# Score turns by row-tile pairs of heads, with the first set's units right behind the first stage

### What does this kernel compute?

```python
x = x + 0.5 * ffn(layernorm(x))      # 16 experts of 64, top 2, and a shared one of 256
q, k, v = heads(xn @ Wq + bq), heads(xn @ Wk + bk), heads(xn @ Wv + bv)   # H = 16, HS = 8
scores = einsum('bhqd,bhkd->bhqk', q, k) / SCALE
scores = where(causal_mask, -1e12, scores)
attn = einsum('bhqk,bhkd->bhqd', softmax(scores), v)
x = x + attn @ Wm + bm
x = x + 0.5 * ffn(layernorm(x))
```

### What does the change do?

- The stacks have 6 products of parts (48 rows) instead of 9, and 64 rows a head: two heads lie in one tile, one on partitions 0 to 63 and one on 64 to 127. A turn takes a pair of heads: two matmuls on different row halves of the array, into two banks, and one reduction by VectorE over both. A set has 24 such turns.
- The causal mask is added by TensorE: four small matmuls (identity halves by mask halves) in every diagonal turn. VectorE's fused add-and-maximum with its accumulator read becomes a plain maximum.
- The units of a set take the heads in the order 0, 2, 1, 3, so that neighbours use different row halves.
- The rows of both stacks are put in order by the stores (12 a chunk), pads included, and each stack is loaded by one DMA a chunk and set. Both sequences have their own stacks.
- 11 pair turns of set 0 (all of its first half and "max0" among them) run inside the first stage, 4 in its tail, and 9 between the first three units. The last chunk's normalisation, transposes and projections go one a unit between the first units, in bank 7; the first units have two banks.

```diff
-HALF0 = [(0, h, i, 0) for i in range(TC) for h in range(HQ)]
-HALF1 = [(1, h, i, p) for i in range(TC) for h in range(HQ) for p in range(2)]
+HALF0 = [(0, p, i, 0) for i in range(TC) for p in range(PAIRS)]
+HALF1 = [(1, p, i, piece) for i in range(TC) for p in range(PAIRS) for piece in range(2)]
...
-O_BANK, A_BANKS, ST_BANKS = 0, (1, 2, 3, 4), (5, 6, 7)
+O_BANK, A_BANKS, ST_BANKS = 0, ((1, 2), (3, 4)), (7, 5, 6)
+FIRST_BANKS = (5, 6)
...
+def first_turns_at():
+    at = {}
+    def put(slots, turns):
+        for n, turn in enumerate(turns):
+            at.setdefault(slots[n * len(slots) // len(turns)], []).append(turn)
+    put([(u, x) for u in range(2) for x in (1, 3)] + [(2, 1)], [(0, k) for k in LATE_KS])
+    put([(2, 3)], [(1, k) for k in range(OLD + 1)])
+    put([(3, 1), (3, 3)], [(1, k) for k in range(OLD + 1, OLD + 4)])
+    put([(u, x) for u in range(TC, NU) for x in (1, 3)], [(1, k) for k in range(OLD + 4, NTURN)])
+    return at
...
             def a_turn(N, k):
...
-                half, h, i, piece = turn
-                w = CH if half > piece else (i + 1) * P
-                pe.matmul(ps[:, bank, 0:w], Qs[:, n, half, h, i * P:(i + 1) * P], Ks[:, n, piece, h, 0:w],
-                          start=True, stop=True).then_inc(a_psum, 1)
+                half, p, i, piece = turn
+                diag = half == piece
+                w = (i + 1) * P if diag else CH
+                for g in range(2):
+                    r = g * GROUP
+                    ins = pe.matmul(ps[:, banks[g], 0:w], Qs[r:r + ROWS, b, n, half, p, i * P:(i + 1) * P],
+                                    Ks[r:r + ROWS, b, n, piece, p, 0:w], start=True, stop=not diag)
+                if diag:
+                    for x in range(2):
+                        for g in range(2):
+                            r = g * GROUP
+                            ins = pe.matmul(ps[:, banks[g], i * P + x * GROUP:w], eye2[r:r + GROUP, x, :],
+                                            mask2[r:r + GROUP, x, x * GROUP:P], start=False, stop=x == 1)
+                ins.then_inc(a_psum, 1)
...
             def scores_t(U, x):
...
-                pe.matmul(ps[:, st_bank(i), 0:w],
-                          Ks[:, n, j // TC, h, (j % TC) * P:(j % TC + 1) * P],
-                          Qs[:, n, cc, h, CH - w:CH], start=True, stop=True).then_inc(st_psum, 1)
+                r = slice(g * GROUP, g * GROUP + SHIFT + 2)
+                pe.matmul(ps[:, st_bank(i), 0:w], Ks[r, b, n, j // TC, p, (j % TC) * P:(j % TC + 1) * P],
+                          Qs[r, b, n, cc, p, CH - w:CH], start=True, stop=True).then_inc(st_psum, 1)
...
-            first.turn_y(NCH - 1, FRONT_BANK)
-            for k in range(EARLY + 4, NTURN):
-                a_turn(0, k)
-                if k == EARLY + 11:
-                    turn_xa(NCH - 1, FRONT_BANK)
...
+            pe.wait_ge(v_ready, NCH - 1)
+            first.turn_y(NCH - 1)
             for U in range(NN * NU):
                 N, u = U // NU, U % NU
-                for h in range(HQ):
-                    scores_t(U, h)
-                    for k in TURNS_AT[u, h]:
-                        if N + 1 < NN or k == OLD:
-                            a_turn(N + 1, k)
+                for x in range(HQ):
+                    scores_t(U, x)
+                    for M, k in turns_in(N, u, x):
+                        a_turn(M, k)
+                if N == 0:
+                    if u == 1:
+                        turn_xa(NCH - 1)
+                    if u in (2, 3):
+                        project_qk(NCH - 1, u - 2)
+                    if u == 4:
+                        project_v(NCH - 1)
...
-                dst = m2[:, N % 2, h, i, piece:piece + 1] if half else mmx[:, N % 2, 0, h, i:i + 1]
-                if half > piece:
-                    dve.reduce_max(dst, ps[:, bank, :], AX.X).then_inc(a_done, 1)
-                else:
-                    w = (i + 1) * P
-
-                    dve.tensor_tensor_reduce(out=ps[:, bank, 0:w], in0=ps[:, bank, 0:w], in1=mask[:, CH - w:CH], scale=1.0,
-                                             scalar=-3e38, op0=ALU.add, op1=ALU.max, accum_out=dst).then_inc(a_done, 1)
+                half, p, i, piece = turn
+                w = (i + 1) * P if half == piece else CH
+                dst = m2[:, N % 2, p:HQ:PAIRS, i, piece] if half else mmx[:, N % 2, 0, p:HQ:PAIRS, i]
+                dve.reduce_max(dst, ps[:, banks[0]:banks[1] + 1, 0:w], AX.X).then_inc(a_done, 1)
```

More of the change, by code:

```diff
@@ L50 @@
 CB = S // CH
-ROWS = 9 * HS
+PRODUCTS = [(0, 0), (0, 1), (1, 0), (1, 1), (0, 2), (2, 0)]
+GROUP = P // 2
+PAIRS = HQ // 2
+ROWS = len(PRODUCTS) * HS
 SHIFT = ROWS
@@ L87, in cost @@
     def cost(turn):
[L88 to L91, removed]
+        if isinstance(turn, str):
+            return 500
+        half, p, i, piece = turn
+        return 100 + 2 * (CH if half > piece else (i + 1) * P)
+    slots = [(u, x) for u in range(NU) for x in (1, 3)]
+    share = [(unit_shape(*UNITS[u])[1] + 100) * (3 if x == 1 else 1) for u, x in slots]
     total, all_turns = sum(share), sum(map(cost, TURNS))
@@ L115, with turns_in @@
 FRONT_BANK2 = 3
[L116 to L129, removed]
+EARLY_BANKS = (4, 5)
+EARLY_PLACES = [(NCH - 2, 8), (NCH - 2, 9), (NCH - 1, 0)] + [(NCH - 1, f) for f in range(2, NF)]
+EARLY_BEFORE_WEIGHTS = 3
+FIRST_KS = [k for k in range(NTURN) if k != OLD]
+EARLY_TURNS = len(EARLY_PLACES)
+EARLY_AT = dict(zip(EARLY_PLACES, FIRST_KS))
+TAIL_KS = FIRST_KS[EARLY_TURNS:EARLY_TURNS + 4]
+LATE_KS = FIRST_KS[EARLY_TURNS + 4:]
+HEADS = (0, 2, 1, 3)
+def first_turns_at():
[8 more added lines that the diff above has]
+    return at
+FIRST_AT = first_turns_at()
+def turns_in(N, u, x):
+    if N == 0:
+        return FIRST_AT.get((u, x), ())
+    return [(N + 1, k) for k in TURNS_AT.get((u, x), ()) if N + 1 < NN or k == OLD]
 SECOND_Y = {(CB, 0): 0, (CB, 4): 1, (NCH - 1, 4): 2}
@@ L140, in st_bank, with st_ring, banks_of @@
 def st_bank(i):
[L142 to L149, removed]
+    if i < NFIRST:
+        return FIRST_BANKS[i % len(FIRST_BANKS)]
+    return ST_BANKS[(i - NFIRST) % len(ST_BANKS)] if i < NLAST else LAST_BANKS[(i - NLAST) % len(LAST_BANKS)]
+def st_ring(i):
+    return len(FIRST_BANKS if i < NFIRST else ST_BANKS if i < NLAST else LAST_BANKS)
+def banks_of(a):
+    return EARLY_BANKS if a < EARLY_TURNS else A_BANKS[a % len(A_BANKS)]
 def turns_before(a):
-    if a < EARLY_TURNS:
-        return a - 1 if a > TWO_FROM else a
-    return max(EARLY_TURNS, a - len(A_BANKS) + 1)
+    return a if a < EARLY_TURNS else max(EARLY_TURNS, a - len(A_BANKS) + 1)
 def macaron(nc, x_in, w_gate, w_up, w_down, w_route, Wq, bq, Wk, bk, Wv, bv, Wm, bm, out):
@@ L190, in macaron @@
         neg_half = sb("neg_half", [P, TC])
-        mask = sb("mask", [P, CH], BF16)
+        mask = sb("mask", [P, P], BF16)
+        eye2 = sb("eye2", [P, 2, P], BF16)
+        mask2 = sb("mask2", [P, 2, P], BF16)
         st = sb("st", [P, 2, TC, 6])
@@ L240, in macaron @@
         wr_in = spare0[:, 3 * EH:3 * EH + NR]
-        spare = [oT[:, 1 - b, :, :].rearrange("p n t -> p (n t)") for b in range(2)]
+        spare = [oT[:, b, :, :].rearrange("p n t -> p (n t)") for b in range(2)]
         qf = [v[:, 0:2 * CH].rearrange("p (s t) -> p s t", s=2) for v in spare]
@@ L247, in macaron @@
         ps = ctx.enter_context(nc.psum_tensor("ps", [P, 8, CH], F32))
-        parts = nc.dram_tensor("parts", [B, CB, NQ, 2, 3, HS, HQ, CH], BF16, kind="Internal").ap()
+        rows = nc.dram_tensor("rows", [2, B, CB, NQ, 2, GROUP, PAIRS, CH], BF16, kind="Internal").ap()
         out_v = out.rearrange("(n p) d -> p n d", p=P)
@@ L287, in macaron @@
         v_ready = sem("v_ready")
-        parts_stored = sem("parts_stored")
-        stack_loaded = [sem(f"stack_loaded{n}") for n in range(NQ)]
+        parts_stored = [sem(f"parts_stored{k}") for k in range(NCH)]
+        stack_loaded = [[sem(f"stack_loaded{c}{n}") for n in range(NQ)] for c in range(CB)]
+        pieces_loaded = sem("pieces_loaded")
         shift_loaded = [sem(f"shift_loaded{h}") for h in range(2)]
@@ L327, in _ @@
             sp.wait_ge(pads_done, 1)
-            for stack, value in ((Qs, 0), (Ks, 1)):
-                sp.dma_start(stack[ROWS:P, :, :, :, :].rearrange("r n c h t -> r (n c h) t"),
-                             pads[:, value, :].unsqueeze(1).broadcast_to([P - ROWS, NQ * CB * HQ, CH])).then_inc(pads_loaded, 16)
+            for w in range(2):
+                sp.dma_start(rows[w, :, :, :, :, ROWS:, :, :].rearrange("b c n g r p t -> (b c n g) (r p) t"),
+                             pads[:, w, :].unsqueeze(1).broadcast_to([B * CB * NQ * 2, PAIRS * (GROUP - ROWS), CH]))\
+                    .then_inc(pads_loaded, 16)
@@ L332, in store_parts @@
+            sp.wait_ge(sel_done, 1)
+            sp.wait_ge(mask_done, 1)
+            for src, dst in ((identb, eye2), (mask, mask2)):
+                for g in range(2):
```

(110 more changed lines are left out.)

63 lines of the change are left out of this document (24 added, 39 removed).

### What did one profiled run look like?

One profiled execution on the slowest core, in us unless ns is written; L12 is line 12 of the kernel. 1 busy time (PEld: TensorE's weight loads), 2 busy tenths in 40 slices (PEclk: granted clock), 3 DMA queues, 4 the chain that ended last, 5 costly groups with the idle time before them and its releaser, 6 DMA issues.

```text
span 507.7 us, 8282 instructions
## 1 busy us (share of the span) xinstructions
PE 467.3 (92%) x2680; PEld 247.0 (49%) x2680; DVE 395.3 (78%) x1247; ACT 321.7 (63%) x689; POOL 185.9 (37%) x195
## 2 busy tenths in 40 slices
PE   1699999999968999999999999999998999999995
PEld 0377666666633333333333333333343777777773
DVE  2959767779777999999998999989735677686853
ACT  5364676564645677777777777777687646555542
POOL 6655545535373203031212212030312445454554
PEclk9999999999998899999999999999999999999998
DMA  9750000402411531103030300000000000000000
GB/s 254 171 131 1 1 2 0 110 1 74 129 31 33 138 114 40 58 11 87 1 97 1 98 0 4 0 2 2 3 1 0 1 1 3 0 23 21 1 21 21
DMA packets 18031, 21.38 MB, mean 42 GB/s; under 512 B 2692, under 2 KB 15428, under 8 KB 17988
## 3 DMA queue, kind: packets, MB, share of 16 engines
q1 hardware_dynamic: 17988, 20.86, 15.5%
HBM read 12.79 MB, written 4.19 MB: 33 GB/s over the span
## 4 chain that ended last, share of the span: by engine, by line
PE 70%; DVE 14%; ACT 6%; issue 4%; POOL 4%; DMA 1%; POOLq 0%; DVEq 0%; ACTq 0%
PE ps L919 13%; PE ps L906 11%; PE ps L887 11%; PE ps L727 6%; PE ps L729 6%; PE ps L728 6%; DVE m L1193 3%; PE ps L787 3%; PE ps L771 3%; PE ps L784 2%; PE ps L785 2%; DVE ps L1197 2%; POOL hl L445 2%; ACT pr L706 2%; ACT xn L504 2%
## 5 line engine op out<-in xcount | busy, mean ns | idle before, releaser
L706 ACT ACTIVATE pr<-ps 128x512 f32<-128x512 f32 (+3 forms) x384 | 159.4, 496 | 55.5 <-PE ps L906 55.5
L445 POOL TENSOR_TENSOR hl<-pr,hh 128x512 fp32r<-128x512 f32 x80 | 103.4, 1294 | 105.3 <-ACT hh L547 105.2
L1197 DVE CUSTOM_DVE_ANT_0 ps<-ps,mask 128x128 f32<-128x128 f32 (+3 forms) x256 | 121.4, 500 | 6.2 <-PE ps L887 5.2
L887 PE MATMUL ps<-Ks,Qs 128*128 128x512 bf16 (+3 forms) x384 | 117.0, 333 | 9.6 <-DVE m L1193 3.9
L906 PE MATMUL ps<-Qs,Ks 128*128 128x512 bf16 (+3 forms) x384 | 115.1, 332 | 1.0
L485 POOL TENSOR_SCALAR_AFFINE_SELECT pr<-pr 128x512 f32<-128x512 f32 x64 | 42.2, 659 | 180.4 <-ACT pr L706 180.4
L1193 DVE TENSOR_REDUCE m<-ps 128x1 f32<-128x512 f32 x128 | 87.6, 685 | 14.8 <-PE ps L887 14.8
L1110 DVE TENSOR_TENSOR pr<-ps,pr 128x512 f32<-128x512 f32 x80 | 55.1, 688 | 54.3 <-ACT pr L517 46.4
L517 ACT ACTIVATE pr<-ps 128x512 f32<-128x512 f32 x80 | 47.7, 596 | 59.5 <-PE ps L729 58.6
L919 PE MATMUL ps<-pr,Vs 128*9 128x512 f32 (+3 forms) x768 | 79.9, 488 | 2.4 <-ACT pr L706 1.8
L906 PEld LDWEIGHTS ps<-Qs,Ks 128*128 128x128 bf16 x384 | 35.7, 98 | 83.8 <-ACT pr L706 69.9
(11 more groups left out here) (127 smaller groups left out, 593.5 us busy)
## 6 DMA issues: line engine op xcount, KB each, us to landing
Qs<-parts SPq DMA_DIRECT2D x16, 288.0 KB
Ks<-parts SPq DMA_DIRECT2D x48, 96.0 KB
parts<-oT SPq DMA_DIRECT2D x16, 192.0 KB, 3.3
Qs<-pads SPq DMA_DIRECT2D x1, 1792.0 KB
Ks<-pads SPq DMA_DIRECT2D x1, 1792.0 KB
out_dram<-x SPq DMA_DIRECT2D x4, 256.0 KB, 2.3
x<-in_x SPq DMA_DIRECT2D x1, 768.0 KB, 10.2
oT<-in_w_gate SPq DMA_DIRECT2D x1, 640.0 KB, 5.0
```

The source lines that it names most:

```text
L445: pool.tensor_tensor(hl[:, g % 2, :], hid_h[:, g % 2, :], hh[:, g % 2, :].bitcast(F32), ALU.subtract)\
L706: act.activation(pr[:, U % NPB, h, 0:w], ps[:, st_bank(i), 0:w], ACT.Exp).then_inc(exp_done, 1)
L887: pe.matmul(ps[:, bank, 0:w], Qs[:, n, half, h, i * P:(i + 1) * P], Ks[:, n, piece, h, 0:w], start=True, stop=True).then_inc(a_psum, 1)
L1197: dve.tensor_tensor_reduce(out=ps[:, bank, 0:w], in0=ps[:, bank, 0:w], in1=mask[:, CH - w:CH], scale=1.0, scalar=-3e38, op0=ALU.add, op1=A ...
```

### What were the times without the change?

| what | value |
|---|---|
| time, median of 3 runs | 510.2 us (509.61 to 510.25) |
| the profiled execution's own time, its span | 509.43 us, 507.7 us |
| TensorE busy | 467.3 us, 92% |
| VectorE busy | 395.3 us, 78% |
| ScalarE busy | 321.7 us, 63% |
| GpSimd busy | 185.9 us, 37% |
| granted TensorE clock, mean | 0.987 of full speed |

### What happened to the run time?

New time over old: 1.0136, so slower.

| | before | after |
|---|---|---|
| median | 510.23 us (4 runs, 509.61 to 510.84) | 516.22 us (4 runs, 514.16 to 521.68) |
| ratio | 1 | 1.0136, 95% interval 1.0077 to 1.0196 |
| profiled execution: time, span, mean granted clock | 509.43 us, 507.7 us, 0.987 | 521.68 us, 520.0 us, 0.957 |

The change made the kernel slower, by 1.4%, with an interval clear of 1. The profiled execution is the slowest of the four, so its trace shows more loss (12.3 us of span) than the medians do (6.0 us). The four have granted clocks of 0.957, 0.967, 0.983 and 0.980 and times of 521.7, 518.1, 514.3 and 514.2 us, so 0.01 of clock goes with an estimated 3 us.

What follows compares the result with a forecast made beforehand. The prediction took TensorE to bound the attention, with VectorE close behind. From 510 us it took 16 for shorter sets and 11 for the earlier start, and added 2 for the first stage: 485 us, between 474 and 499.

Steps and rivals of the forecast that it cites:

- shorter sets: In the attention's sets: a set takes about 25 us, 2.7 less; 16 us gained over six sets.
- an earlier start of the attention: Between the stages, 147 to 165 us: units start there, beside some 10 us of late turns; 11 of 18 us gained.
- 2 us for the first stage: In the first stage: carrying 11 pair turns instead of 18 single ones costs an estimated 2 us.
- The prediction's own way to a slower kernel: In the sets: row halves don't overlap, masks add 4 us to TensorE's 27.7 a set; 527 us; chance of slower 0.09.
- The row pairs: In a set's turns: score matmuls on two row halves run at the same time, saving TensorE about 7 us.
- VectorE's work in a set: In a set: twenty-four reductions over two banks take 22.9 us, with the small turns about 24.2.
- The failed step: In the sets: TensorE's work falls to some 25 us, so a set takes about 25 us instead of 27.7.

### Why was the prediction wrong?

It forecast 485 us, 25 us faster: 16 us from shorter sets and 11 from an earlier start of the attention, less 2 us for the first stage. Measured were 516.2 us against 510.2, 6 us slower. In the traces the three terms came out as 2 us (at full clock) and 4 us gained and 9 lost, which makes an estimated 513 us; the rest lies in the first sets and in the clock. The prediction's own way to a slower kernel (row halves that don't overlap) was not what happened.

**The row pairs do what was forecast.** The 48 score matmuls of a set's turns keep TensorE busy 7.4 us instead of 14.4 (forecast about 7 less), and the mask matmuls cost 4.2 (forecast 4). VectorE's work in a set came to 23.1 us (forecast 24.2), TensorE's to 24.8 (forecast 25).

**The failed step: a set's new length was taken to be the new work of its busiest engine, TensorE, with nothing for waits.** The forecast was 25 us a set instead of 27.7, 16 us in six sets. At full clock a set went from 27.65 to 27.32 us, 2 us in six sets, although TensorE's work went from 27.3 to 24.8. With 2.6 us of slack on TensorE the set's length follows the order of its instructions: first exponential of a unit, fourth scores into the freed bank, product with v, first scores of the next unit, next exponential. ScalarE has three banks and pauses 0.3 to 1.0 us about once a unit, 6.4 us a set (7.0 before). That the amount of work is not what sets the length is shown by two kernels with the same TensorE and VectorE work in another order: with the product with v behind the third scores a set took 30.2 us, with the turns spread over three places 27.9. That the loop is, is shown by cutting its members: with the product with v halved a set took 25.35 us, with VectorE's reductions halved 26.37, without the mask matmuls 26.85, each in or near the range that the loop gave. The loop is not the whole account: for the two reordered kernels it had forecast about 25 and 26.0 us. It left out that VectorE's reduction of two banks takes 1.22 us, and that TensorE, in order, stands before a turn until a pair of banks is free.

**The first stage lost 8.7 us, not 2.** The estimate of 2 us looked at the number of turns inside the stage and not at what an early turn waits for. One needs the second chunk's stack, whose rows now leave in 12 stores (8.3 us to issue) instead of 4 (2.3 us) and land at 137.4 us; TensorE stands 4 us and then runs at half clock. With that turn and the two behind it placed later the stage ended 5.8 us earlier, at 144.2 us. The other 2.9 us are near the forecast 2. The time of the whole kernel, 515.5 us, fell by less than its noise.

**The start of the attention gained 4.2 us, not 11.** The first exponential came at 157.2 instead of 165.0 us, but the first half of set 0 took 25 us instead of 13: ten late pair turns, each with a reduction of up to 1.2 us, stand between the units (ten by the code and the trace; the description of the change says 9, and 11 instead of 10 in the first stage, because it counts a small turn among the pairs there), with only two banks for scores, VectorE without a break from 158 to 166 us and TensorE at 1.2 GHz from 160 to 168. With the reductions halved, 4.4 of the missing 7 us came back. The last chunk's projections stand there too; what they and the two banks cost alone was not tried.

**A cost that was not in the sum: the clock.** In the profiled execution, the slowest, the distances from set 0 to set 3 came to 91.0 us, 8.1 more than before, with TensorE at half clock near 204, 218 and 248 us; later sets at full clock take 27.3. Not all of that is clock: with the reductions halved, and at full clock throughout, the first of the three still took 28.4 us where a later set took 26.4. By the four runs of the changed kernel 0.01 of mean clock is worth an estimated 3 us. The mean was 0.987 in the profiled execution before and 0.957 to 0.983 after, which by that rate is some 4 of the median's 6 us. Runs at an equal clock say less: the changed kernel took 514.2 and 514.3 us at 0.980 and 0.983, the kernel before 510.4 to 510.6 in its five runs at 0.981, so 3.7 us are left with no difference in clock. Some 2 to 4 of the 6 us go with the clock. Without the mask matmuls it fell to 0.916 to 0.934, and the kernel took 529.9 us with shorter sets. The Trainium skill (TensorE: Matmul & The Clock Gate, "A second HAM failure mode: psum-queue depth-cycling") says that short idle times of TensorE between groups of matmuls can let its clock swing between half and full. The traces agree in part: the dips in the sets came in kernels whose TensorE stands often and briefly (idle 2.6 us a set at full clock, 0.3 in the kernel before). But with the reductions halved TensorE is idle 2.2 us a set and seven distances in a row ran at full clock, and issuing the off-diagonal pairs twice did not lift the mean (0.957 to 0.977, 525.5 us), so what sets the dips off stays open.

**The main cause.** TensorE, in order, now stands before pair turns: for a DMA once in the first stage (4.0 us), and for VectorE's 1.2 us reductions between the units, six to eight times in a steady set. What the row pairs freed became idle time of TensorE. With VectorE's reductions cut to half of their columns, and nothing else changed, the kernel took 501.2 us, ratio 0.9826 to the kernel before: 15 us less than the changed kernel, and 13 less than its two runs at the same mean clock. In the traces 4.4 us of it lie at the start of the attention, 9.9 from set 0 to set 3, and 2.9 in the three sets behind. So the waits for VectorE more than account for the 6 us lost; they don't give the forecast 25 us back. That run cuts both the amount of VectorE's work and the length of each reduction. Which of the two counts is not shown: no kernel reduced the two banks one after the other.

### What carries over to other kernels?

Work taken off an engine that is busy 99% of a stretch need not shorten the stretch (here 2.6 us less work, 0.3 us less time): look for an engine that pauses once a round at the same place, follow the round through the in-order queues, and count what stands between the release and the restart. Coarser pieces save fixed costs, but each holds its buffers longer (here one reduction over two banks, 1.22 us, instead of 0.69 us over one), and an in-order engine passes a wait for them on to work that has nothing to do with it. Before work is moved forward, ask for each piece when its data lands.

### What was not expected of the hardware?

- Taking TensorE work away slowed the kernel by 14 us (529.9 against 516.2) while its sets at full clock became shorter; the mean granted clock fell from 0.957-0.983 to 0.916-0.934.
- Half clock was granted where TensorE had only short pauses, as near 218 us: its longest pause from 206 us on was 0.41 us, and it was busy 1.55 of 2 us just before. The same instructions 58 us later ran at full clock, the product with v in 1.05 us instead of 1.89.
- Runs of the changed kernel differed by 7.5 us (514.2 to 521.7), with the clock; the four of the kernel before beside them by 1.2.
